# Mode weights in one block per step, real part shared, and three row buffers, in a spectral convolution kernel

## The diff under test

The host lays both weight arrays out by step (an order of the same values). Each step's weights are one transfer of 2 MB, 16 KB on each partition; four such blocks are resident, and block n+4 is asked for when step n is mixed. GpSimd makes only minus the imaginary part; the second product of a step reads it and the real part in place through an access pattern of two segments. The row buffers are three instead of two, and the five image buffers and the transformed halves lie in one tensor `work`. The copy of the mixed values takes another order, since the products come out as real and imaginary blocks. The cores of the diff:

```diff
-        assert WCH <= min(PIX, FSZ) and 2 * MBS <= min(PIX, FSZ)
-        raw_at = [quarter[1:3], [row5[:, :], half_f[1]]]
-        RAW = [[v[:, :WCH].rearrange("p (d e q r) -> p d e q r", d=C, e=2, q=M2) for v in pair] for pair in raw_at]
-        SWAPPED = [[v[:, s * MBS:(s + 1) * MBS].rearrange("p (d q r) -> p d q r", d=C, q=M2) for s in range(2)]
-                   for v in (half_f[0], quarter[3])]
-
-        L = [ubuf[:, 0:PIX], quarter[0]]
+        assert WN <= PIX and 2 * NEG_N <= FSZ
+        RAW_AT = [(B - XS + i) % XS * PIX for i in range(4)]
+        NEG_AT = [F0 + i * NEG_N for i in range(2)]
+        RAW = [work[:, o:o + WN].rearrange("p (s q r d) -> p s q r d", s=2, q=M2, r=RI) for o in RAW_AT]
+        NEG = [work[:, o:o + NEG_N].rearrange("p (s q d) -> p s q d", s=2, q=M2) for o in NEG_AT]
+
+        def turned(n, s, q):
+
+            o = (s * M2 + q) * C
+            neg, real = NEG_AT[n % 2] + o, RAW_AT[n % 4] + RI * o
+            return bass.AP(work, neg, [[WORK, P], [real - neg, RI], [1, C]])
+
+        L = [ubuf[:, 0:PIX], X[(B - 1) % XS], half_f[1][:, 0:PIX]]
...
-            def load_weights(r, s):
-                i, run = r % 2, 2 * M2 * RI
-                for g in range(G4):
-                    t0 = NI * (g if s == 0 else G4 - 1 - g)
-                    src = (w1, w2)[s].rearrange("d c t q r -> c d (t q r)")[:, :, t0 * M2 * RI + r * run:
-                                                                            t0 * M2 * RI + (r + 1) * run]
-                    dst = raw_at[i][s][C * g:C * (g + 1), :WCH]
-                    sp.dma_start(dst.rearrange("p (d n) -> p d n", d=C), src).then_inc(w_in[i][s], 16)
+            def load_weights(n):
+                sp.dma_start(work[:, RAW_AT[n % 4]:RAW_AT[n % 4] + WN], w[n]).then_inc(w_in[n % 4], 16)
 
             def load_rows(n):
                 src = low_rows[n, 0:P * PIX].rearrange("(p x) -> p x", p=P)
-                sp.dma_start(L[n % 2], src).then_inc(l_in[n % 2], 16)
+                sp.dma_start(L[n % LS], src).then_inc(l_in[n % LS], 16)
 
             def store_rows(n):
                 sp.wait_ge(cor_added, NG * (n + 1))
@@ -271,43 +272,34 @@
                     for g in range(G4):
                         part = slice(s * LOW + g * B, s * LOW + (g + 1) * B)
                         dst = out[:, s * (H - M1) + NI * g + n].rearrange("b w c -> b (w c)")
-                        sp.dma_start(dst, L[n % 2][part]).then_inc(l_out[n % 2], 16)
+                        sp.dma_start(dst, L[n % LS][part]).then_inc(l_out[n % LS], 16)
 
             for b in range(XS):
                 load(b)
                 if b == 0:
                     sp.dma_start(const[:, :], tables).then_inc(tables_in, 16)
             for b in range(B):
-                if b == B - 1:
-                    sp.wait_ge(u_ready, NQ * B)
-                    sp.wait_ge(modes_done, 2 * B)
-                    load_weights(1, 1)
                 store(b)
                 if b + XS < B:
                     reload(b + XS)
-                elif b in (B - 5, B - 4):
+                elif b < B - 1:
                     stored(b)
-                    load_weights(0, b - (B - 5))
-                elif b == B - 2:
-                    stored(b)
-                    load_weights(1, 0)
+                    load_weights(b - (B - XS))
 
             stored(B - 1)
-            load_rows(0)
-            load_rows(1)
-            for n in range(NI):
+            for n in range(LS):
+                load_rows(n)
+            for n in range(NI + 1):
+                if n < 4:
+                    sp.wait_ge(mixed, MIXES * (n + 1))
+                    load_weights(n + 4)
                 if n >= 1:
                     store_rows(n - 1)
-                    if n + 1 < NI:
-                        sp.wait_ge(l_out[(n - 1) % 2], 16 * 2 * G4 * ((n - 1) // 2 + 1))
-                        load_rows(n + 1)
-                r = (n + 3) // 2
-                if n >= 1 and r < NI // 2:
-                    sp.wait_ge(mixed, MIXES * (2 * r - 2))
-                    load_weights(r, (n + 1) % 2)
-            store_rows(NI - 1)
-            for s in range(2):
-                sp.wait_ge(l_out[s], 16 * 2 * G4 * (NI // 2))
+                if n >= 2 and n + 1 < NI:
+                    sp.wait_ge(l_out[(n - 2) % LS], 16 * 2 * G4 * ((n - 2) // LS + 1))
+                    load_rows(n + 1)
+            for s in range(LS):
+                sp.wait_ge(l_out[s], 16 * 2 * G4 * len(range(s, NI, LS)))
 
...
-            eye3 = minus_eye.unsqueeze(2).to_broadcast([P, C, M2])
+            eye3 = minus_eye.unsqueeze(1).to_broadcast([P, M2, C])
 
             def prepare(n, s):
-                i, e = n // 2 % 2, n % 2
                 if n == 0 and s == 0:
                     pool.wait_ge(tables_in, 16)
                     pool.wait_ge(modes_done, 2 * (B - 1))
                     pool.wait_ge(u_ready, NQ * (B - 1))
-                if n == 1 and s == 0:
-                    for j, piece in enumerate(x_out[(B - 3) % XS]):
-                        pool.wait_ge(piece, (16, 16 * G4, 16 * G4)[j] * ((B - 3) // XS + 1))
                 if n >= 2 and s == 0:
                     pool.wait_ge(mixed, MIXES * (n - 1))
-                if e == 0:
-                    pool.wait_ge(w_in[i][s], 16 * G4 * (n // 4 + 1))
-                raw, swapped = RAW[i][s][:, :, e], SWAPPED[e][s]
-                nc.gpsimd.tensor_tensor(swapped[:, :, :, 1], raw[:, :, :, 0], eye3, ALU.add)
-                nc.gpsimd.tensor_scalar(swapped[:, :, :, 0], raw[:, :, :, 1], -1.0, 1.0, ALU.mult, ALU.mult)
-                nc.gpsimd.tensor_tensor(raw[:, :, :, 0], raw[:, :, :, 0], eye3, ALU.add).then_inc(w_ready, 1)
+                if s == 0:
+                    pool.wait_ge(w_in[n % 4], 16 * (n // 4 + 1))
+                raw = RAW[n % 4][:, s]
+                nc.gpsimd.tensor_scalar(NEG[n % 2][:, s], raw[:, :, 1, :], -1.0, 1.0, ALU.mult, ALU.mult)
+                nc.gpsimd.tensor_tensor(raw[:, :, 0, :], raw[:, :, 0, :], eye3, ALU.add).then_inc(w_ready, 1)
 
...
-                nc.vector.tensor_copy(MBv[:, u * KQ:(u + 1) * KQ],
-                                      bank[u][:, :].rearrange("p (q d r) -> p q d r", q=KQ, r=RI)).then_inc(mix_copied, 1)
+                nc.vector.tensor_copy(MBv[:, u * KQ * RI:(u + 1) * KQ * RI],
+                                      bank[u][:, :].rearrange("p (m d) -> p m d", d=C)).then_inc(mix_copied, 1)
 
...
-                        nc.tensor.matmul(o[s], operand[:, q, 0], RAW[i][s][:, :, e, kw, :], start=True, stop=False)
+                        nc.tensor.matmul(o[s], operand[:, q, 0], RAW[n % 4][:, s, kw], start=True, stop=False)
                     for s, operand in halves:
-                        last = nc.tensor.matmul(o[s], operand[:, q, 1], SWAPPED[e][s][:, :, kw, :], start=False,
+                        last = nc.tensor.matmul(o[s], operand[:, q, 1], turned(n, s, kw), start=False,
...
+def by_step(w1, w2):
+
+    pair = [np.asarray(w).reshape(C, C, G4, NI, M2, RI) for w in (w1, w2)]
+    pair[1] = pair[1][:, :, ::-1]
+    return np.ascontiguousarray(np.stack([w.transpose(3, 2, 1, 4, 5, 0) for w in pair], 3).reshape(NI, P, WN))
+
+
```

More of the change, by code:

```diff
@@ L52 @@
 BDW = G4 * B
-WCH = C * 2 * M2 * RI
+WN = 2 * M2 * RI * C
+NEG_N = 2 * M2 * C
+LS = 3
 DP = C // 2
@@ L56 @@
 MBS = C * MODE
+WORK = XS * PIX + 2 * FSZ
 XIN = 16 * 4
@@ L92, with build @@
 NCONST = H + W + 2 * MODE + 2 * MODE + 2 * W + P + C
-def build(nc, x, w1, w2, tables, out):
+def build(nc, x, w, tables, out):
     ctx = ExitStack()
@@ L115, in build @@
         spec = sb("spec", NI * ROW2)
-        rows4 = sb("rows4", 4 * PIX)
-        row5 = sb("row5", PIX)
-        fbuf = sb("fbuf", 2 * FSZ)
+        work = sb("work", WORK)
         ubuf = sb("ubuf", C * UW)
@@ L130, in build @@
         eps = sb("eps", 2)
-        quarter = [rows4[:, i * PIX:(i + 1) * PIX] for i in range(4)]
-        half_f = [fbuf[:, i * FSZ:(i + 1) * FSZ] for i in range(2)]
-        X = (quarter + [row5[:, :]])[:XS]
+        F0 = XS * PIX
+        X = [work[:, i * PIX:(i + 1) * PIX] for i in range(XS)]
+        half_f = [work[:, F0 + i * FSZ:F0 + (i + 1) * FSZ] for i in range(2)]
         Xwc = [v.rearrange("p (w c) -> p w c", c=C) for v in X]
@@ L145, in build @@
         MB = mb[:, :]
-        MBv = MB.rearrange("p (d q r) -> p q d r", q=M2, r=RI)
+        MBv = MB.rearrange("p (d m) -> p m d", m=MODE)
         BDS = KQ * RI * BDW
@@ L198, in build @@
         added = sem("added")
-        w_in = [[sem(f"w_in{i}_{s}") for s in range(2)] for i in range(2)]
+        w_in = [sem(f"w_in{i}") for i in range(4)]
         w_ready = sem("w_ready")
@@ L207, in build @@
         cor_added = sem("cor_added")
-        l_in = [sem(f"l_in{s}") for s in range(2)]
-        l_out = [sem(f"l_out{s}") for s in range(2)]
+        l_in = [sem(f"l_in{s}") for s in range(LS)]
+        l_out = [sem(f"l_out{s}") for s in range(LS)]
         MIXES = 2 * NU
@@ L538, in correct @@
                 if m == 0:
```

(8 more changed lines are left out.)

## The computation

```python
# x (16,128,128,32) f32; w1, w2 (C=32, D=32, 32, 32, 2) f32
def _gn(v, G=32, eps=1e-05):        # 32 groups of one channel
    m = jnp.mean(g, axis=(1, 2, 4), keepdims=True)
    s = jnp.var(g, axis=(1, 2, 4), keepdims=True)
    return ((g - m) / jnp.sqrt(s + eps)).reshape(v.shape)

def _L0_conv_ref(x, w1, w2):
    xc = jnp.transpose(x, (0, 3, 1, 2))
    ft = jnp.fft.rfft2(xc, axes=(-2, -1)) / scale
    w1c = w1[..., 0] + 1j * w1[..., 1]
    w2c = w2[..., 0] + 1j * w2[..., 1]
    # einsum('bctq,dctq->bdtq') on the low modes, others stay
    ft = ft.at[:, :, :m1, :m2].set(_compl_mul2d(ft[:, :, :m1, :m2], w1c))
    ft = ft.at[:, :, -m1:, :m2].set(_compl_mul2d(ft[:, :, -m1:, :m2], w2c))
    out = jnp.fft.irfft(ft, n=W, axis=-1) * scale      # along W only
    return jnp.transpose(out, (0, 2, 3, 1))

return x + _L0_conv_ref(_gn(x), L0_conv_w1, L0_conv_w2)
```

## Where the time went without the edit

| | before |
|---|---|
| time, median of three | 593.63 us |
| the profiled execution | 591.65 us, span 589.9 us |
| TensorE busy | 458.0 us (78%), mean granted clock 0.914 |
| VectorE, ScalarE, GpSimd busy | 366.7, 379.3, 327.3 us |
| DMA | 42668 packets, 118.75 MB, 36336 of them under 2 KB; 201 GB/s |

### Its profile

The page is one execution under the profiler, slowest core; times in us unless marked ns, Lnnn a source line. Parts: engine busy times, 40 slices in busy tenths (PEclk is TensorE's granted clock), DMA queues, the critical chain, the costliest instruction groups (busy, mean ns, idle before and its releaser), DMA issues.

```text
span 589.9 us, 12932 instructions
## 1 busy us (share of the span) xinstructions
PE 458.0 (78%) x4992; PEld 402.2 (68%) x4992; DVE 366.7 (62%) x673; ACT 379.3 (64%) x994; POOL 327.3 (55%) x329
## 2 busy tenths in 40 slices
PE   0799999999999999999999957949940299139860
PEld 0787888888888888888888736848840288138850
DVE  3559767867876796688675606338860087308870
ACT  1888878888797888878888665737750078218400
POOL 3276697678669766966886995606030543073000
PEclk9999999999999999999999967869995599759975
DMA  8901668768866876786597549975798997982886
GB/s 358 386 2 56 181 189 236 191 169 239 237 181 181 241 186 227 186 242 177 177 229 179 166 142 183 241 293 108 225 233 235 203 272 159 246 219 108 164 267 142
DMA packets 42668, 118.75 MB, mean 201 GB/s; under 512 B 3568, under 2 KB 36336, under 8 KB 36464
## 3 DMA queue, kind: packets, MB, share of 16 engines
q1 hardware_dynamic: 42608, 117.93, 74.0%
HBM read 67.58 MB, written 50.33 MB: 200 GB/s over the span
## 4 chain that ended last, share of the span: by engine, by line
PE 40%; DVE 17%; DMA 11%; SPq 11%; ACT 9%; issue 7%; POOL 2%; POOLq 0%; DVEq 0%
PE bank L584 9%; PE bank L597 7%; DVE rows L468 7%; SPq L262 5%; ACT fbuf L419 5%; PE bank L570 4%; PE bank L615 4%; PE bank L616 4%; PE bank L647 3%; PE bank L645 3%; SPq L274 3%; DVE rows L542 2%; SPq L242 2%; DVE row L468 2%; PE bank L670 2%
## 5 line engine op out<-in xcount | busy, mean ns | idle before, releaser
L419 ACT ACTIVATE fbuf<-bank,mb 128x128 f32<-128x128 f32 x512 | 158.6, 492 | 19.7 <-PE bank L584 17.9
L455 ACT ACTIVATE bd<-spec 32x256 f32<-32x256 f32 x256 | 107.5, 420 | 98.7 <-PE bank L647 95.2
L468 DVE TENSOR_TENSOR rows<-bank,rows 128x512 f32<-128x512 f32 x104 | 115.0, 1176 | 40.9 <-PE bank L570 40.9
L584 PEld LDWEIGHTS bank<-const,bd 128*128 128x128 f32 x1024 | 128.0, 195 | 17.4 <-issue 14.3
L584 PE MATMUL bank<-const,bd 128*128 128x128 f32 x1024 | 135.1, 279 | 2.5 <-ACT fbuf L419 2.5
L378 POOL TENSOR_TENSOR ubuf<-fbuf,mb 128x512 f32<-128x512 f32 x64 | 82.1, 1283 | 44.0 <-issue 40.8
L570 PE MATMUL bank<-const,ubuf 128*128 128x128 f32 x512 | 80.0, 290 | 15.2 <-DVE rows L468 10.9
L570 PEld LDWEIGHTS bank<-const,ubuf 128*128 128x128 f32 x512 | 66.0, 195 | 27.0 <-issue 26.9
L379 POOL TENSOR_TENSOR ubuf<-fbuf,mb 128x512 f32<-128x512 f32 x64 | 82.0, 1281 | 0.0
L326 POOL TENSOR_SCALAR bd<-rows 128x512 f32<-128x512 f32 x52 | 60.7, 1168 | 29.6 <-PE bank L584 24.1
L474 DVE BATCH_NORM_STATS2 mb<-rows 128x6 f32<-128x256 f32 x208 | 70.9, 442 | 8.3 <-DMA rows<-x_in_dram 8.3
(11 more groups left out here) (70 smaller groups left out, 783.1 us busy)
## 6 DMA issues: line engine op xcount, KB each, us to landing
out_dram<-rows SPq DMA_DIRECT2D x13, 1024.0 KB, 7.6
low_rows<-rows SPq DMA_DIRECT2D x104, 128.0 KB
rows<-x_in_dram SPq DMA_DIRECT2D x9, 1024.0 KB
rows<-x_in_dram SPq DMA_DIRECT2D x18, 512.0 KB
rows<-x_in_dram SPq DMA_DIRECT2D x4, 2048.0 KB
rows<-w_dram SPq DMA_DIRECT2D x16, 512.0 KB, 9.7
ubuf<-low_rows SPq DMA_DIRECT2D x4, 2048.0 KB, 8.3
rows<-low_rows SPq DMA_DIRECT2D x4, 2048.0 KB, 9.3
```

The lines of the kernel that those rows point to most:

```text
L419: last = nc.scalar.activation(F[:, 1:FW, ch], a_bank[g % 2][:, c * H:(c + 1) * H], ACT.Copy, scale=rstd[:, par * C + ch:par * C + ch + 1])
L455: last = nc.scalar.activation(BD[v % BDN][part, :, :, to * B:(to + 1) * B], sn[part, s, u * KQ:(u + 1) * KQ], ACT.Copy)
L468: nc.vector.tensor_tensor(rows, t_bank[m % 2][:, :].rearrange("p (c w) -> p c w", w=W), rows, ALU.add).then_inc(added, 1)
L584: last = nc.tensor.matmul(a_bank[g % 2][:, c * H:(c + 1) * H], XC[g % NXC][:, c, :], along_h, start=True, stop=True)
```

## A guess before measuring

The prediction took the eight mode steps to be bound by TensorE lacking weights, with 16.4 us a step when fed. Its terms were 593.6 - 54 - 10 - 5 + 8, about 532 us, range 518 to 551.

## Measured

The edit saved 10.2% of the run time.

The kernel after takes 534.11 us (median of four, 529.7 to 538.24); the kernel before took 592.86 us in the same call. By these medians 58.8 us are gone. The ratio, 0.8977 with a 95% interval of 0.8911 to 0.9044, leaves out the run of 538.24 us, which counts as slow.

What follows compares the result with a forecast made beforehand.

Steps and rivals of the forecast that it cites:

- Both weight waits go, about 54 us: In mode steps 4 to 7, TensorE's waits of 32.0 and 21.7 us behind prepared weights should vanish, saving about 54 us.
- The third buffer lets the rows of the last step come early, about 10 us: At the kernel's end, a third row buffer should let the rows of step 7 load early, saving about 10 us.
- The start gains 5 us: At the start of the mode steps, first-round loads holding the queue and step 0's row wait should ease, saving 5 us.
- DMA gives some 280 GB/s at most, so 5 to 10 us come back as waits for rows: In steps 1 to 3, 6 MB asked for in 16.4 us exceeds DMA's 280 GB/s, costing 5 to 10 us.
- The 8 us set aside for this: In the forecast sum, 8 us added back for the mode steps' waits for rows, put at 5 to 10 us.
- The way to slower: In the mode steps, weight loads crowd correction transfers and strided weight reads double the mixing: about 600 us; slower, chance 0.02.

## Review

### Why the prediction was right

The prediction was 532 us in a range of 518 to 551, and 534.11 us was measured. Its reading of the cause holds; several terms of the sum were mis-sized, and the errors cancelled. That the two numbers agree within 2 us is luck.

**The main cause.** The weights of the eight mode steps now arrive before TensorE needs them, because SyncE's in-order queue no longer holds them up. In the kernel before, a turn of that queue was 10 us of issuing stores, a wait for their landing, a row load and 10.5 us of issuing half of the weights of two steps in runs of 512 B: 24 to 33 us, for a step that takes TensorE 16.4 us. TensorE stood 32.0 and 21.7 us for weights; after the change, not at all. With long runs put alone into the kernel before, it took 573.65 us (from 591.33); with both halves of the weights of two steps asked for in the same turn, alone, 575.77 (from 593.0); with both, 553.5. One block for each step, the smaller preparation and the new copy order in place of that gave 545.38 us, and the third row buffer on top 534.24, which is the time of the full change. Put back alone into the kernel after, the short runs cost some 18 us (552.75) and two row buffers 5 us (539.02); asking for the weights behind the stores (534.24) and the old speed of the copy (534.74) changed nothing. Not separated: how much of the 8 us between 553.5 and 545.38 belongs to the blocks and how much to the smaller preparation, and how much of the long runs' gain comes from the freed queue and how much from the DMA engines, which moved 214 GB/s when full with 512 B runs and 425 with 16 KB runs.

**Both weight waits go, about 54 us.** They did go. But the stretch in which they lay, from the transposes of step 1 to those of step 7, shrank by 46.5 us (157.6 to 111.1) and not by 54. TensorE now stood still in it for 17.4 us with nothing that the trace shows it waiting for, against 3.8 before. Part of that was won back by the clock: in the kernel before it was down to 0.51 in the 20 us from 440 us on, in which TensorE did nothing. Over the whole stretch the mean granted clock rose from 0.84 to 0.95, and TensorE was busy for 90.6 us instead of 95.6.

**The third buffer lets the rows of the last step come early, about 10 us.** This step failed as put. From the last transposes to the end it is 28.1 us before and 28.0 after: before, VectorE got the rows at 568 us, but it had waited only 2.2 us for them, and the tail did not get shorter. The buffer is worth something, 5 us by the medians with weights asked for ahead (539.02 us with two buffers) and 11 us with weights asked for behind the stores (545.38 against 534.24), but in the middle of the stage: it takes the wait for landed stores out of the queue's turn.

**The start gains 5 us.** It gained 6.9 by the transposes of step 1 (404.2 to 397.2). In the kernel before, the last loads of the weights of steps 2 and 3 held the queue from 355 to 370 us, and the stores of the last image began after them, at 370.13 us; in the kernel after they began at 362.82.

**DMA gives some 280 GB/s at most, so 5 to 10 us come back as waits for rows.** This step failed. It scaled the ceiling up from stretches in which the DMA engines were 0.73 and 0.87 busy, though the page of the kernel before has 386 GB/s in one slice at its start. The windows of the kernel after (us, busy by engine, clock, DMA share, GB/s) show more:

```profile
380.00:400.00 20.00, 13.49 (x252) 12.12 (x249) 12.24 (x14) 11.20 (x28) 6.12 (x4) 0.83 1.00 425
400.00:420.00 20.00, 16.62 (x395) 15.12 (x393) 16.75 (x19) 13.91 (x34) 7.32 (x5) 1.00 0.98 326
420.00:440.00 20.00, 17.80 (x372) 16.22 (x368) 16.23 (x18) 14.52 (x35) 6.74 (x4) 0.91 0.93 299
```

A queue of long runs moved 425 GB/s while it did little but read, and about 300 to 326 in the mix of the steps. No correction after the first waited for its rows. The 8 us set aside for this were used up by something else, the standing still of TensorE named above: 6.42 us of it are one gap between two products at 446 us, and the step there took 26.0 us instead of 16.4. What that was stays open. The trace has one pointer: between 443 and 450 us no packet of the queue that the profile calls "instruction" moved, the next one (16 KB) came at 450.2 us, and TensorE went on at 452.62. In the run with the weights asked for behind the stores a gap of 4.22 us ended at 449.71, 2.4 us after such a packet at 447.3. That TensorE waited there for instructions held up behind the data would fit, but no run tests it.

**The way to slower.** It had two parts, weight blocks that crowd out the rows, and strided reads of the turned weights that slow the mixing. Neither came. One product of the mixing takes 230 to 233 ns on average in the kernel after, against 230 to 253 before, and after the first correction none waited for rows.

### What to carry to other kernels

Write down one turn of each in-order queue (issue time of every transfer in it, and every wait it stands in) and compare it with the step of the engine that is to be fed. A transfer of many short runs holds the queue and fills the DMA engines, and everything behind it pays. Taking one part out of a turn gives less than its length when a wait in the same turn fills the gap: here 10.5 us of issuing less made a turn 5.2 us shorter and the kernel 17.7 us faster, and the wait for landed stores had to be moved as well, by another order or another buffer.

### What the runs showed of the hardware that was not expected

- The issue of 2 MB took SyncE's queue 10.1 to 11.0 us in four transfers of 512 B runs (steps 4 to 7 of the kernel before) and a median of 0.36 us in one of 16 KB runs. While 512 B runs were being issued the DMA engines were full: 214 GB/s in ten such microseconds of the run that asks for both halves in one turn, against 425 GB/s in long runs.
- Eight row stores (2 MB) took 9.4 to 12.3 us to issue in the kernel before, and the last landed 5 us after its issue. Behind 4 MB of loads issued in long runs they took 3.9 to 4.8 us to issue, and the last landed 13.8 to 16.7 us after its issue. From the first issue to the last landing that is 13 to 16 us against 17 to 22. An estimate of a turn has to take the loaded number.
- A copy of 128x512 floats from PSUM took VectorE 692 ns when it wrote pairs of neighbours at a stride of 256 B, 1048 ns when it wrote single values at that stride, and 692 ns again when it wrote 16 neighbours and read PSUM at a stride. The Trainium skill, "SBUF — State Buffer", section "Door 1: The DMA port swizzle", says that SBUF has lines of 16 bytes and needs at least two accesses to a line for full bandwidth; the trace agrees, with two values to a line at the full rate and one at two thirds of it.
- GpSimd's addition of minus the unit matrix rose from 1.93 us to 2.37 us with the new order of the weights, while its negation fell from about 1.2 to 1.05 us.
